# Half a weight piece first, one round's routing moved, one wait moved, in a two-layer adapter kernel

### What is the reference?

```python
def layer0(x):                       # x [64, 64, 1024]
    y = einsum('bct,bcd->bdt', x, weights[condition])        # mix tokens within a sample
    base = y @ W_base.T + b_base
    route_w = best 2 of softmax(y @ W_gate.T), made to sum to 1   # 8 experts
    h = einsum('bnd,erd->bner', y, A)                        # rank 16 each
    return x + base + einsum('bner,eor->bno', h * route_w, B)

def layer1(x):
    z = einsum('bsi,boi->bso', x, weight[adapter_ids])       # adapter picked per sample
    scores = 8 * softmax(z @ Wr.T + br)
    low = einsum('bsd,hrd->bshr', z, A1)
    return x + 2 * einsum('bshr,hor,bsh->bso', low, B1, scores)
```

### Which lines change?

The first weight piece is loaded as two transfers of 256 KB with a semaphore each, and the first fold waits for the second half only at its fifth block. TensorE does the first round's mix and gates before it waits for the copies of the last folded units; that wait now stands ahead of the base product. VectorE does the first round's hg copies and routing after the split of b0 and before the splits of w0's second half.

```diff
--- before.py
+++ after.py
@@ -153,6 +153,7 @@
         ids_landed = sem("ids_landed")
         small_landed = sem("small_landed")
         ag1_landed = sem("ag1_landed")
+        first_landed = sem("first_landed")
         unit_landed = [sem(f"unit_landed{s}") for s in range(STAGE)]
         unit_done = sem("unit_done")
         unit_copied = sem("unit_copied")
@@ -297,7 +298,11 @@
             sp.dma_start(ids[:, SAMPLES:], adapter_ids).then_inc(ids_landed, 16)
             sp.dma_start(ag1_raw[:, :, :].rearrange("p k n -> p (k n)"), ag1).then_inc(ag1_landed, 16)
             e = first_adapter(sp)
-            for c in range(KC):
+
+            piece = w1[bass.ds(KC * e, 1), :, :].rearrange("a p n -> (a p) n")
+            sp.dma_start(stage[:, 0, 0:T], piece[:, 0:T]).then_inc(first_landed, 16)
+            sp.dma_start(stage[:, 0, T:D], piece[:, T:D]).then_inc(unit_landed[0], 16)
+            for c in range(1, KC):
                 load_unit(e, c)
             sp.wait_ge(const_set, 5)
             sp.wait_ge(small_landed, 48)
@@ -342,9 +347,14 @@
 
             def fold(n):
                 for c in range(KC):
-                    pe.wait_ge(unit_landed[c], 16 * n + 16)
+                    if c == 0 and isinstance(n, int):
+                        pe.wait_ge(first_landed, 16)
+                    else:
+                        pe.wait_ge(unit_landed[c], 16 * n + 16)
                     pe.wait_ge(unit_copied, KC * n + c + 1)
                     for oc in range(KC):
+                        if c == 0 and oc == HALF and isinstance(n, int):
+                            pe.wait_ge(unit_landed[0], 16)
                         mm = pe.matmul(base_ps[c % BANKS][:, 0:HG], stage[:, c, oc * P:(oc + 1) * P],
                                        ag1_raw[:, oc, :], start=(oc == 0), stop=(oc == KC - 1))
                     mm.then_inc(unit_done, 1)
@@ -456,11 +466,10 @@
 
             def iteration(q, r, l1=True, toks=ALL):
                 first = isinstance(q, int) and r == 0
-                for k in range(KC):
-                    mix(q, r, k)
-                if first:
-                    pe.wait_ge(g_split, 1)
-                gates(q, r)
+                if not first:
+                    for k in range(KC):
+                        mix(q, r, k)
+                    gates(q, r)
                 for k in range(KC):
                     if first:
                         pe.wait_ge(side_lo, 1 + k)
@@ -498,6 +507,11 @@
             total = adapters_in_use(pe)
             with pe.Fori(1, total) as n:
                 fold(n)
+
+            for k in range(KC):
+                mix(0, 0, k)
+            pe.wait_ge(g_split, 1)
+            gates(0, 0)
             pe.wait_ge(unit_copied, KC * total + BANKS)
             iteration(0, 0, l1=False)
             pe.wait_ge(side_lo, SIDES)
@@ -840,18 +854,16 @@
                 dve.tensor_tensor(row, row, bank, ALU.add).then_inc(final_done, 1)
 
             def iteration(q, r, l1=True, toks=ALL):
-                for k in range(KC if l1 else 0):
-                    yT_low(q, r, k)
-                copy_hg(q, r, 0)
-                if l1:
+                if l1:
+                    for k in range(KC):
+                        yT_low(q, r, k)
+                    copy_hg(q, r, 0)
                     x1T_low(q, r - 1, 0)
-                copy_hg(q, r, 1)
-                if l1:
+                    copy_hg(q, r, 1)
                     x1T_low(q, r - 1, 1)
-                copy_hg(q, r, 2)
-                copy_hg(q, r, 3)
-                routing(q, r)
-                if l1:
+                    copy_hg(q, r, 2)
+                    copy_hg(q, r, 3)
+                    routing(q, r)
                     for i in range(2, PER):
                         x1T_low(q, r - 1, i)
                         sum_low(q, r - 1, i - 2)
@@ -879,6 +891,10 @@
             for k in range(KC):
                 split(w_hi[:, k, 0:T], w_lo[:, k, 0:T], w_raw[:, k, 0:T], w_landed[k], k)
             split(b0_hi[:, :], b0_lo[:, :], b0_raw[:, :], b_landed[0], HALF0)
+
+            for t in range(TILES):
+                copy_hg(0, 0, t)
+            routing(0, 0)
             for k in range(0, KC, 2):
                 split(w_hi[:, k:k + 2, T:D], w_lo[:, k:k + 2, T:D], w_raw[:, k:k + 2, T:D], w_landed[KC + k // 2],
                       HALF1 + k // 2)
```

### What does the profiler show before the change?

One profiled execution on the slowest core, in us unless ns is written; L12 is line 12 of the kernel. 1 busy time (PEld: TensorE's weight loads), 2 busy tenths in 40 slices (PEclk: granted clock), 3 DMA queues, 4 the chain that ended last, 5 costly groups with the idle time before them and its releaser, 6 DMA issues.

```text
span 734.2 us, 12343 instructions
## 1 busy us (share of the span) xinstructions
PE 719.7 (98%) x4502; PEld 645.3 (88%) x4502; DVE 340.5 (46%) x887; ACT 113.8 (16%) x309; POOL 57.8 (8%) x115
## 2 busy tenths in 40 slices
PE   8999998999999999999999999999999999999996
PEld 8999997898889988898889888988889888998996
DVE  2000296056525554465426561655346543674644
ACT  2222300031102110022003200311012100320111
POOL 1222310001100010001000110001000000010100
PEclk9999999999999999999999999999999999999999
DMA  7899991506654467248714764447634782395542
GB/s 281 319 417 385 385 411 31 223 4 193 235 207 166 143 229 283 101 135 295 280 74 177 233 242 186 174 138 238 261 122 146 244 298 87 144 340 205 221 185 72
DMA packets 38705, 156.23 MB, mean 213 GB/s; under 512 B 8837, under 2 KB 11909, under 8 KB 28421
## 3 DMA queue, kind: packets, MB, share of 16 engines
q1 hardware_dynamic: 27714, 78.72, 28.2%
q0 software_dynamic: 9216, 71.31, 28.2%
q10 hardware_dynamic: 1730, 5.58, 1.9%
HBM read 133.24 MB, written 22.35 MB: 212 GB/s over the span
## 4 chain that ended last, share of the span: by engine, by line
PE 90%; DVE 4%; DMA 2%; SPq 2%; issue 1%; ACT 0%; POOLq 0%; DVEq 0%
PE base_ps L339 17%; PE base_ps L340 17%; PE base_ps L341 17%; PE base_ps L348 8%; PE out_ps L408 4%; PE low_ps L408 4%; PE mix_both L362 4%; PE mix_both L373 3%; PE out_ps L362 2%; PE low_ps L362 2%; PE out_ps L339 2%; PE out_ps L340 2%; PE out_ps L341 2%; DVE w_lo L681 1%; PE low_ps L373 1%; PE out_ps L373 1%
## 5 line engine op out<-in xcount | busy, mean ns | idle before, releaser
L339 PE MATMUL base_ps<-yT,w_hi 128*128 128x512 f32 (+1 forms) x576 | 213.6, 371 | 1.3 <-DVE xT L801 1.1
L341 PE MATMUL base_ps<-yT,w_hi 128*128 128x512 f32 (+1 forms) x576 | 211.6, 367 | 0.0
L340 PE MATMUL base_ps<-yT,w_lo 128*128 128x512 f32 (+1 forms) x576 | 211.4, 367 | 0.0
L339 PEld LDWEIGHTS base_ps<-yT,w_hi 128*128 128x128 f32 x576 | 108.4, 188 | 21.2 <-DVE xT L801 4.0
L341 PEld LDWEIGHTS base_ps<-yT,w_hi 128*128 128x128 f32 x576 | 108.4, 188 | 18.1
L340 PEld LDWEIGHTS base_ps<-yT,w_lo 128*128 128x128 f32 x576 | 108.5, 188 | 15.8
L840 DVE TENSOR_TENSOR xT<-xT,out_ps 128x512 f32<-128x512 f32 (+1 forms) x53 | 35.4, 668 | 102.8 <-PE out_ps L341 102.8
L348 PE MATMUL base_ps<-ag_raw,stage 128*128 128x136 f32 x640 | 75.2, 280 | 1.6 <-DMA stage<-in_w 1.0
L348 PEld LDWEIGHTS base_ps<-ag_raw,stage 128*128 128x128 f32 x640 | 74.4, 190 | 2.5 <-issue 1.4
L950 POOL DMA_DIRECT2D adapter<-folded x60 | 31.9, 532 | 564.7 <-PE low_ps L408 491.3
L697 DVE TENSOR_TENSOR x1T<-xT,x1T 128x256 fp32r<-128x256 f32 x120 | 45.4, 420 | 59.5 <-ACT x1T L571 59.5
(11 more groups left out here) (158 smaller groups left out, 848.0 us busy)
## 6 DMA issues: line engine op xcount, KB each, us to landing
adapter<-folded POOLq DMA_DIRECT2D x63, 1088.0 KB, 5.4
stage<-in_w SPq DMA_DIRECT2D x40, 512.0 KB, 7.6
x_rows<-in_x SPq DMA_DIRECT2D x32, 512.0 KB, 8.8
xT<-in_x_turned SPq DMA_DIRECT2D x16, 1024.0 KB, 6.0
out<-xT SPq DMA_DIRECT2D x28, 512.0 KB, 2.7
folded<-adapter ACTq DMA_DIRECT2D x10, 544.0 KB, 6.7
w_raw<-in_w SPq DMA_DIRECT2D x8, 256.0 KB, 8.1
w_raw<-in_w SPq DMA_DIRECT2D x4, 512.0 KB, 12.0
```

The lines of the kernel that those rows point to most:

```text
L339: pe.matmul(dst, st_hi, mv_lo, start=start, stop=False, skip_group_check=True)
L340: pe.matmul(dst, st_lo, mv_hi, start=False, stop=False, skip_group_check=True)
L341: return pe.matmul(dst, st_hi, mv_hi, start=False, stop=stop, skip_group_check=True)
```

### How long did it take before?

| what | value |
|---|---|
| median of the runs | 736.33 us |
| the profiled execution's own time | 735.89 us |
| its span in the profile | 734.2 us |
| TensorE matmul busy | 719.7 us (98%) |
| VectorE, ScalarE, GpSimd busy | 340.5, 113.8, 57.8 us |
| granted TensorE clock | full in all 40 slices |
| chain that ended last | PE 90%, DVE 4%, DMA 2%, SyncE's queue 2% |
| first round: split of b0 ends | about 103.8 us |
| first round: splits of w0's second half and b1 | 103.8 to 113.2 us |
| first round: hg copies and routing on VectorE | 113.1 to 118.1 us |

### Did it help?

Run time stayed within half a per cent, down by 0.44%.

The kernel after takes 733.35 us, the median of seven runs (732.18 to 735.07), against 736.43 us of the kernel before in the same comparison (735.84 to 738.26, seven runs). The ratio is 0.9956 with a 95% interval of 0.9943 to 0.9969, that is 3.2 us less, between 2.3 and 4.2 us. The forecast was 734.2 us, between 733.0 and 735.3.

A forecast was written before the change was run, and what follows sets the result against it. The matrix engine, busy 98% of the span, was taken as the bound, so only its waits could be won. Routing -2.1, mix -0.5 and first piece +0.5 summed to -2.1 us: 734.2 us, between 733.0 and 735.3.

The forecast's parts named there:

- The routing: Turn of the routed rows, first round: TensorE's 2.1 us wait for VectorE goes; late splits give nothing back.
- The mix's wait for the last copy: First mix: TensorE's 0.5 us wait for ScalarE's copy of the last unit goes.
- The first piece: First fold starts 0.5 us earlier, but SyncE's extra issue lengthens the second adapter's wait to 1.8 us: net loss 0.5 us.
- The fear that several units would be held up: Second adapter: extra issue and smaller first transfers delay several units, each another 0.5 us, giving back 1.5 to 2 us: 736.0 us.

### Why was the prediction right, and where it was short?

The main cause of the gain of 3.2 us (2.3 to 4.2) is that TensorE no longer waits 2.1 us for VectorE's routing in the first round. With VectorE's new order alone the kernel took 733.53 us where before took 735.47, 2.1 us less (1.4 to 2.8). The first mix that no longer waits for ScalarE's last copy of the fold adds a smaller gain, and the halved first piece takes some back, up to about 1 us. The time came out 0.85 us below the forecast and inside its range, but two of the three terms were mis-sized, in opposite directions.

- **The routing, forecast at 2.1 us with nothing coming back: right.** VectorE was to do the first round's routing ahead of the later splits. That order alone gained 2.1 us by the medians, and 1.9 and 2.3 us among runs of like clock (0.999 and above, and 0.997 and 0.998). The wait row of 2.1 us is absent from the profile after. The splits of w0's second half and b1 end at 119.1 us instead of 113.2, and the low part of hwT, which the forecast put at about 119, starts at 119.10 and is used from 122.7 on. No wait for a split appears.
- **The mix's wait for the last copy, forecast at 0.5 us: the mechanism was right, the term was too small.** The wait row of 0.54 us counts only the engine's idle time. The mix now starts 0.37 us ahead of the start of the last copy instead of 0.33 us after it, 0.70 us in all, and with this part of the change alone the way from the last copy to ScalarE's copy of hwT, the routed rows turned, was 0.81 us shorter (33.67 against 34.48). Timed alone it took 734.31 against 735.52 us, a ratio of 0.9984 (0.9968 to 1.0001), which suggests a gain but just fails to exclude none; among runs with a granted clock of 0.999 and above it took 733.55 against 734.33 us. The two parts fit together: VectorE's new order alone shortened that way by 2.31 us (to 32.17), the sum is 3.12 us, and the full change shortened it by 3.08.
- **The first piece, forecast as a net loss of 0.5 us because the extra transfer delays the second adapter: the mechanism was shown, the loss was nearer 1 us.** The half piece lets the first fold start at 7.13 and 7.32 us in two profiles; with a whole piece it started between 7.50 and 8.06 in five. But the one issue more in SyncE's stream makes the second adapter's first unit 0.8 to 1.1 us late, not 0.5, and TensorE's wait for it goes from 0.8 us to 1.7 and 2.0 us (forecast: 1.8). The issue itself put the first of the wc loads 0.27 and 0.55 us late; the rest arose among these eight loads, where each reads a value before it is issued: the last two gaps between their starts were 1.7 and 2.2 us where the kernel before had 1.2 and 1.7. Why they were longer is open. With the piece alone TensorE also waited 0.8 us for the next unit, and the fold ended 0.90 us late (85.30 against 84.40). The fear that several units would be held up came true for two of them, but gave back less than the 1.5 to 2 us put on it. With the piece alone the kernel took 736.33 against 735.47 us, +0.4 us (-0.3 to +1.2), which does not settle the sign; between runs of like granted clock (the mean on record for each run, which is 0.999 or above where the clock did not fall) it lost 1.4 us (0.999 and above, 5 runs each) and 1.0 us (0.997 and 0.998, 6 runs against 15). That the issue is at fault was shown by amplifying it: four more issues for the first adapter's last unit, with the first piece whole, moved the unit by 2.3 us, made the wait 3.2 us and the kernel 3.7 us slower (2.3 to 5.0). With the second half of the piece issued by ScalarE instead, SyncE's unit was back at 20.34.
- **What the sum left out: the clock.** Behind the 2.0 us wait the profile after has the granted clock at 0.50, the level of 1.2 GHz, from about 24.8 to 28.2 us. At half speed these 3.4 us do the work of 1.7, so the fold lost about 1.7 us in that execution on top of its wait: ScalarE's copies of the second adapter are 2.60 us behind those of before. Some 0.7 came back within the fold (1.85 at its last copy), as later units no longer were waited for. With the piece alone the clock did not fall there, but behind the routing's wait at about 120 us. The routing change takes away a pause behind which the clock fell in two of the four profiles that had it, so its worth on average may be more than the 2.1 us of its row; VectorE's new order alone, at 2.1 us, does not show such an excess, and in its profile the clock fell in the tail instead. The Trainium skill, page "TensorE: Matmul & The Clock Gate", section "HAM oscillation — how this bites in real kernels", describes waits for a DMA behind which TensorE is throttled again and the next tile starts cold. The profile after agrees, with 0.50 right behind 2.03 us of waiting; the profile of the piece alone, with 1.00 behind 1.74 us, does not show it, and the waits of that section are longer, about 3 to 5 us.

The forecast sum was -2.1 us. With the terms as the traces have them it is -2.3 for the routing, -0.8 for the mix and +0.9 for the piece: -2.2 us. That it is so near the forecast is luck, as the gains and the loss were both put too small. It is 1.0 us short of the measured 3.2 and just outside the interval. The three parts timed alone add to -2.1 - 1.2 + 0.4 = -2.9 us, inside it. What makes the rest is open. Part of it may lie in the kernel before, which took 736.43 us beside the full change and 735.47 and 735.52 us in the two other comparisons, in which the full change did not run. Part may be a wait of the later rounds that the forecast left out, for an adapter read back from memory: 1.1 us before and 0.8 us after, and 0.6 to 1.3 in the six other profiles. The clock's falls, which lie in different places from run to run, are a third candidate.

Whether the kernel would be better off without the halved piece is not shown directly: without it the kernel gained 3.6 us (2.7 to 4.6) on another comparison, against 3.2 (2.3 to 4.2) with it. The loss of the piece alone at like clock, and the spans of the two profiles with one stretch at the lower clock each (730.9 us without it, 731.7 with it), say that it would.

### What carries over to other kernels?

Before giving an engine one more transfer to issue, read on in that engine's stream: what is queued behind it, and does anybody already wait for it? Here an early start of up to 0.9 us at one end of SyncE's stream was paid back 15 us later as a longer wait at the other. And move small work that the matrix engine waits for ahead of large work that nobody wants yet: 5 us of routing went ahead of 9.3 us of splits that had over 10 us of room.

### What did the runs show of the hardware?

- One more transfer from SyncE costs about 0.54 us of its stream (starts at 3.32, 3.87 and 4.41), half a piece as much as a whole one. Where each load needs a value read from memory first, as for wc, most starts are about 1.24 us apart (9.90, 11.16, 12.39 in the kernel before), and single ones 1.7 to 2.2. The Trainium skill, page "DMA: Bandwidth & Descriptors", section "🔬 Latency and other measured facts", gives a floor of about 600 ns for a `tensor_load`; with the 0.54 us this makes an estimate of 1.14 us, near the 1.24 of the trace.
- Behind pauses of TensorE of about 1 to 3 us the clock fell to 1.2 GHz for about 3.4 us in some executions and not in others. The same 2.1 us wait for the routed rows was followed by a clock of 1.00 in the profile of before and in that of the mix's wait alone, and by 0.50 in those of the piece alone and of the four more issues. Every profile has two pauses of 1.0 and 0.9 us in the tail. Behind them the clock fell in those of before (from about 727.4 us), of the change without the halved piece, of the change with the second half issued by ScalarE, and of VectorE's new order alone; in the other four it stayed at 1.00 until TensorE had finished.
- Such a fall costs up to about 1.7 us, half of the 3.4, and it makes single profiles differ by as much as a part of the change under study. The tail of before's profile had one and that of after had none, worth 1.2 us of their difference of 2.5. The mean granted clock of a run tells the two kinds apart: the kernel before, beside the experiments, had a median of 734.4 us in its 12 runs at 0.999 and above and of 735.8 us in its 26 runs at 0.997 and 0.998. When two kernels are compared by a few runs each, it pays to look how many of each kind they hold.
- A waiting engine moved earlier can pull the engine it waits for along. VectorE was busy without a gap for 24 us ahead of the routed rows (93.41 to 117.44) and looked like the one that set their time, but its stream began behind the last part of the mix, so with the mix's wait moved alone it came 1.0 us earlier (92.40 to 116.43).
